# Cross-attention prologue: a new order for 67 uses of a four-buffer PSUM ring, with two V low halves moved from VectorE to GpSimd

## Chip, core and metric

The kernel runs on one core of a Trainium2 chip. The metric is the device time of one execution in microseconds (us). Before the change, three runs gave 931.72 us as the median (931.35 to 935.99).

## What is computed

```python
x   = x + cross_attention(layernorm(x), ctx)   # x 1024x128, ctx 6404x96, 8 heads of 64
# q = xn @ Wq, k = ctx @ Wk, v = ctx @ Wv, softmax(q k^T / 8) v, then @ Wo + bo
x   = x + ffn(layernorm(x))                    # one step of a gated cell (wf, wi, wc, wo, ...)
```

Nearly all work is attention: 1024 queries against 6404 keys for each of 8 heads. Matrix products use bf16 pairs: a value is kept as a high half (its bf16 rounding) and a low half (what the rounding left), and a product is the sum of high·high, high·low and low·high.

## The kernel before

**Main phase.** The work runs in 16 groups (8 heads times 2 halves of 512 queries), each of 26 steps of two key tiles of 128. A step is: scores on TensorE, exp on ScalarE (L918), the low half of the probabilities on GpSimd (`low_part`, L440), products with V on TensorE (L676 to L681). While group g runs, VectorE takes the maxima for group g+1 (L1098).

**Prologue.** Before that, everything that group 0 needs has to be made: the context turned so that channels lie on partitions (`context_turned`, seven groups of up to eight tiles, C0 to C6), the normalised x turned (X0, X1), the keys and queries of head 0 (K0 to K3, Q0, Q1), V for all 8 heads (51 tiles as 25 pairs and one single tile, V0 to V25) and the maxima over keys for group 0 (M0 to M25). The main phase begins when VectorE has reduced the partial maxima to `neg_max` (L1167). TensorE then spreads that over rows and ScalarE keeps it as `shift`.

**The ring.** Each of these 67 pieces passes through one of four PSUM buffers of two banks: `sc[0]`, `sc[1]`, `mx`, `accs`. The list `RING` is their order. Piece number n uses buffer n modulo 4, and TensorE may write it only when the piece four places earlier has been released (`turn`, which waits on `ring_free`). What releases a buffer depends on the piece:

- C, X, K, Q: ScalarE copies the high half out (`ring_hi`), then VectorE computes the low half and releases.
- M: VectorE reduces it to a maximum and releases.
- V whose number is in `BY_DVE`: ScalarE casts the high half into `V` (L867), then VectorE computes the low half (L1089) and releases.
- any other V: ScalarE casts the high half, then copies the whole pair as f32 to `prob` in SBUF (L874) and releases. GpSimd, which works from that copy, computes the low half (L394). `prob` has four places for this, so the copy of such a pair waits until GpSimd is done with the fourth such pair before it (`v_lo_pool`).

Each engine has its own instruction list and works strictly through it. The four lists (TensorE, ScalarE, VectorE, GpSimd) are written out by hand and must agree with `RING`. GpSimd's list also holds the layer norm of x (centre, square, inverse root, scale, in two halves), the halves of `Wo`, three products for the gates and some memsets of V's column of ones. The inverse root of the second half of x waits for VectorE's variance of it (L1019, L1021).

Of the kernel before, what the change touches and what calls it, by code (L numbers as in the profile page):

```python
# [16 lines left out]
DH = 64  # L17
# [138 lines left out]
def build(nc, x, ctx_768, Wq, Wk, Wv, Wo, xbo, wf, uf, bf, wi, ui, bi, wc, uc, bc, wo, uo, fbo, in_c, out):  # L156
    stack = ExitStack()
    with stack:
# [188 lines left out]
        def _(pool):  # L347
# [85 lines left out]
            for i in range(8, len(V_TILES)):  # L433
                if i not in BY_DVE:
                    v_low(i)
# [14 lines left out]
        def _(pe):  # L450
# [141 lines left out]
            v_products(0)  # L592
            x_turned(0)
            first_keys(0)
            first_queries(0)
            context_turned(3)
            v_products(1)
            v_products(2)
            first_max_pair(0)
            first_max_pair(1)  # L600
            context_turned(4)
            v_products(3)
            first_keys(1)
            x_turned(1)
            first_max_pair(2)
            first_max_pair(3)
            context_turned(5)
            v_products(4)
            first_queries(1)
            first_max_pair(4)  # L610
            first_max_pair(5)
            context_turned(6)
            v_products(5)
            first_keys(2)
            first_max_pair(6)
            first_max_pair(7)
            v_products(len(V_TILES) - 1)
            v_products(6)
            first_keys(3)
            v_products(7)  # L620
            for n in range(8, 24, 2):
                first_max_pair(n)
                first_max_pair(n + 1)
                v_products(n)
                v_products(n + 1)
            v_products(24)
# [193 lines left out]
        def _(act):  # L820
# [65 lines left out]
            v_high(0)  # L886
            x_high(0)
            first_keys_high(0)
            first_queries_high(0)
            context_high(3)  # L890
            v_high(1)
            v_high(2)
            context_high(4)
            v_high(3)
            first_keys_high(1)
            x_high(1)
            context_high(5)
            v_high(4)
            first_queries_high(1)
            context_high(6)  # L900
            v_high(5)
            first_keys_high(2)
            v_high(len(V_TILES) - 1)
            v_high(6)
            first_keys_high(3)
            for i in range(7, len(V_TILES) - 1):
                v_high(i)
# [91 lines left out]
        def _(dve):  # L999
# [109 lines left out]
            context_low(2)  # L1109
            x_low(0)  # L1110
            first_keys_low(0)
            first_queries_low(0)
            layer_norm_var(x_sq[:, QT:2 * QT, :], QT, 2 * QT, ln_step2, 0)
            context_low(3)
            first_max(0)
            first_max(1)
            context_low(4)
            first_keys_low(1)
            x_low(1)
            first_max(2)  # L1120
            first_max(3)
            context_low(5)
            first_queries_low(1)
            first_max(4)
            first_max(5)
            context_low(6)
            first_keys_low(2)
            first_max(6)
            first_max(7)
            v_low(len(V_TILES) - 1)  # L1130
            first_keys_low(3)
            for n in range(8, 24, 2):
                first_max(n)
                first_max(n + 1)
                for i in (n, n + 1):
                    if i in BY_DVE:
                        v_low(i)
# [158 lines left out]
```

## Time and profile before

| | |
|---|---|
| median of 3 runs | 931.72 us |
| profiled execution, its own time | 934.08 us |
| its span, first to last instruction | 932.3 us |
| outside the span | 1.8 us |
| `neg_max`, the end of the prologue | 85.57 us after the span's start |
| TensorE busy, whole span | 885.4 us (95%) |
| TensorE busy, 100 to 880 us | 772.72 of 780 us |

Times in the trace count from the start of the span. A duration is that of one instruction, and back-to-back instructions overlap a little, so the distance between two starts is the better measure of pace.

### The profile page before, as it was taken

Reading aid. Unit: us, or ns where it says so; the run is one execution under the profiler, and the core shown is the slowest. Engines: PE = TensorE matmul, PEld = TensorE weight load, DVE = VectorE, ACT = ScalarE, POOL = GpSimd, SP = SyncE. Lnnn points to the kernel's source line nnn. Section 1 sums busy time; section 2 is a strip of 40 time slices with the busy share of each in tenths; the row PEclk is TensorE's granted clock in tenths of the full one; section 3 lists DMA queues with packets and bytes.
Section 4 is the critical chain, followed back from the end, with each engine's and each line's share of the span. In section 5 each row is a group of like instructions: output and inputs, shape, how many; then the busy total and the mean of one; then the engine's idle time right before and its main releaser. Section 6 shows DMA issues by size and latency. Waiting matters only on the chain.

```text
span 932.3 us, 31440 instructions
## 1 busy us (share of the span) xinstructions
PE 885.4 (95%) x14413; PEld 535.0 (57%) x14413; DVE 604.6 (65%) x637; ACT 705.6 (76%) x795; POOL 822.4 (88%) x464
## 2 busy tenths in 40 slices
PE   6787999999999999999999999999999999999984
PEld 3322665666656566666656666666566665666551
DVE  4676767666666766676766667676666666674414
ACT  5677878878777878787787778787887877787853
POOL 6656998999999998999999989999899999999980
PEclk9889999999999999999999999999999999999997
DMA  8000000000000000000000000000000000000000
GB/s 206 1 1 1 2 2 2 2 3 2 2 2 2 2 2 3 2 2 2 2 2 3 2 2 2 3 2 3 2 2 2 2 2 2 26 2 2 2 2 23
DMA packets 8012, 7.86 MB, mean 8 GB/s; under 512 B 1416, under 2 KB 6792, under 8 KB 7880
## 3 DMA queue, kind: packets, MB, share of 16 engines
q1 hardware_dynamic: 7448, 4.67, 2.0%
q8 instruction: 113, 1.85, 0.8%
q10 hardware_dynamic: 432, 1.18, 0.4%
q14 instruction: 19, 0.16, 0.1%
HBM read 5.33 MB, written 0.52 MB: 6 GB/s over the span
## 4 chain that ended last, share of the span: by engine, by line
PE 69%; POOL 17%; DVE 8%; ACT 4%; issue 1%; DMA 1%; DVEq 0%; ACTq 0%; POOLq 0%
PE sc L642 21%; POOL prob_lo L440 17%; PE accs L676 10%; PE mx L518 9%; PE accs L678 8%; PE accs L681 8%; DVE part_max L1098 4%; PE sc L662 4%; PE accs L502 2%; ACT V L867 2%; PE accs L504 1%; PE accs L506 1%; ACT prob L918 1%; DVE V L1089 1%; ACT prob L874 1%
## 5 line engine op out<-in xcount | busy, mean ns | idle before, releaser
L440 POOL TENSOR_TENSOR prob_lo<-prob 128x1024 bf16<-128x1024 f32 (+1 forms) x416 | 763.2, 1865 | 54.7 <-ACT prob L918 52.4
L1098 DVE TENSOR_REDUCE part_max<-mx 128x1 f32<-128x1024 f32 x363 | 443.8, 1223 | 223.3 <-PE mx L518 222.8
L918 ACT ACTIVATE prob<-sc 128x1024 f32<-128x1024 f32 (+1 forms) x416 | 396.9, 1006 | 139.0 <-PE sc L662 139.0
L676 PE MATMUL accs<-V,prob 128*128 128x65 bf16 x3264 | 306.2, 193 | 10.6 <-POOL prob_lo L440 8.4
L678 PE MATMUL accs<-V,prob 128*128 128x64 bf16 x3264 | 304.2, 194 | 0.0
L676 PEld LDWEIGHTS accs<-V,prob 128*128 128x128 bf16 x3264 | 228.0, 98 | 65.9 <-issue 33.6
L642 PE MATMUL sc<-q_hi,K 64*128 64x512 bf16 (+1 forms) x1664 | 245.3, 373 | 0.0
L678 PEld LDWEIGHTS accs<-V,prob 128*128 128x128 bf16 x3264 | 232.3, 97 | 0.0
L681 PE MATMUL accs<-V,prob_lo 128*128 128x65 bf16 x3264 | 231.2, 193 | 0.0
L936 ACT CAST sc<-shift 128x1024 f32<-128x1024 bf16 x192 | 188.4, 981 | 6.1
L642 PE MATMUL sc<-q_lo,K 64*128 64x512 bf16 (+1 forms) x832 | 156.5, 373 | 0.0
L681 PEld LDWEIGHTS accs<-V,prob_lo 128*128 128x128 bf16 x3264 | 154.3, 97 | 0.0
L518 PE MATMUL mx<-K,q_hi 64*128 64x512 bf16 x850 | 148.7, 358 | 2.8 <-DVE part_max L1098 1.3
L642 PEld LDWEIGHTS sc<-q_hi,K 64*128 64x128 bf16 x1664 | 79.7, 95 | 71.6 <-issue 1.8
L518 PEld LDWEIGHTS mx<-K,q_hi 64*128 64x128 bf16 x850 | 39.6, 93 | 97.6 <-DVE part_max L1098 63.5
L662 PE MATMUL sc<-shift,ones 64*128 64x512 bf16 x448 | 85.2, 377 | 0.0
L642 PEld LDWEIGHTS sc<-q_lo,K 64*128 64x128 bf16 x832 | 40.6, 94 | 47.9 <-issue 0.6
L394 POOL TENSOR_TENSOR V<-prob,V 128x1024 bf16<-128x1024 f32 x18 | 37.2, 2071 | 22.1 <-ACT prob L874 22.1
L662 PEld LDWEIGHTS sc<-shift,ones 64*128 64x128 bf16 x448 | 21.9, 94 | 28.3 <-ACT shift L928 3.2
L858 ACT CAST K<-accs 128x512 bf16<-128x512 f32 (+1 forms) x49 | 27.2, 555 | 14.1 <-PE accs L506 14.1
L1099 DVE TENSOR_REDUCE part_max<-mx 128x2 f32<-128x528 f32 x31 | 22.0, 709 | 19.0 <-PE mx L518 19.0
L1053 DVE TENSOR_TENSOR K<-accs,K 128x512 bf16<-128x512 f32 (+1 forms) x49 | 31.5, 642 | 0.0
(232 smaller groups left out, 520.3 us busy)
## 6 DMA issues: line engine op xcount, KB each, us to landing
V<-in_ctx_dram ACTq DMA_DIRECT2D x3, 384.0 KB, 6.7
V<-in_ctx_dram SPq DMA_DIRECT2D x3, 384.0 KB, 8.5
V<-in_x_dram SPq DMA_DIRECT2D x2, 256.0 KB, 7.3
K<-in_L_xattn_Wo_dram SPq DMA_DIRECT2D x2, 256.0 KB, 9.5
ctx_lo<-in_x_dram SPq DMA_DIRECT2D x1, 512.0 KB, 4.8
V<-in_L_xattn_Wq_dram SPq DMA_DIRECT2D x1, 256.0 KB, 7.8
out_dram<-xnT_lo SPq DMA_DIRECT2D x1, 256.0 KB, 2.3
out_dram<-V SPq DMA_DIRECT2D x1, 256.0 KB, 2.3
```

The source lines that it names most:

```text
L394: pool.tensor_tensor(V4[:, t:t + 2, :, DH + 1:VW], prob[:, s:s + 2, :].rearrange("p a (h c) -> p a h c", h=HEADS), V4[:, t:t + 2, :, 0:DH] ...
L440: pool.tensor_tensor(prob_lo[:, s, :], prob[:, s, :], prob_hi[:, s, :], ALU.subtract).then_inc(lo_pool, 1)
L518: m = pe.matmul(b[:, a, i * n:(i + 1) * n], q_hi[rows, h % 2, q:q + P], K[rows, h % 2, 0, k:k + n], start=i == 0, stop=True, skip_group_ch ...
L642: m = pe.matmul(sc[step % 2][:, a, 0:n], K[half_rows(a), par, part, s * P:(s + 1) * P], q[half_rows(a), par, at:at + n], start=start, stop ...
L662: m = pe.matmul(sc[step % 2][:, a, :], ones[half_rows(a), :], shift[half_rows(a), g % 2, :], start=False, stop=step % 2 == 0, skip_group_c ...
L676: pe.matmul(acc4[:, qt, :], hi, V[:, off:off + DH + 1], start=t == 0 and qt == 0, stop=False, skip_group_check=True)
L678: pe.matmul(acc4[:, qt, 0:DH], hi, V[:, off + DH + 1:off + VW], start=False, stop=False, skip_group_check=True)
L681: m = pe.matmul(acc4[:, qt, :], prob_lo[:, at, qt * P:(qt + 1) * P], V[:, off:off + DH + 1], start=False, stop=True, skip_group_check=True)
L918: act.activation(p, sc[step % 2][:, :, 0:score_columns(step)], ACT.Exp, scale=SCALE).then_inc(p_ready, 1)
L936: act.copy(sc[step % 2][:, :, 0:n], rows).then_inc(seeded, 1)
L1053: dve.tensor_tensor(K[:, h % 2, 1, a:b], bank[:, 0:b - a], K[:, h % 2, 0, a:b], ALU.subtract).then_inc(bank_free, 1)
L1098: return dve.tensor_reduce(part_max[:, qts[0], piece:piece + 1], b[:, :, :], AX.XY, ALU.max)
```

## The change

The operations are the same but for two: V pairs 8, 10, 15 and 23 go from VectorE to GpSimd, and V pairs 11 and 24 go from GpSimd to VectorE. So VectorE computes 6 low halves of V (V11, V13, V18, V20, V24, V25), where it computed 8, and GpSimd 20, where it computed 18. All else is order: the context is turned nearly in one run (C3 to C6 by place 10 of the ring, where C6 stood at place 23), the first maximum comes later (place 16, was 10), K2, K3, X1 and Q1 come much later, and between maxima mostly one V pair stands where there were two. `RING` and the four lists change together.

```diff
-BY_DVE = [8, 10, 13, 15, 18, 20, 23, len(V_TILES) - 1]
-RING = ("C0 C1 C2 V0 X0 K0 Q0 C3 V1 V2 M0 M1 C4 V3 K1 X1 M2 M3 C5 V4 Q1 M4 M5 C6 V5 K2 M6 M7 V25 V6 K3 V7 M8 M9 V8 V9 "
-        "M10 M11 V10 V11 M12 M13 V12 V13 M14 M15 V14 V15 M16 M17 V16 V17 M18 M19 V18 V19 M20 M21 V20 V21 M22 M23 "
-        "V22 V23 V24 M24 M25").split()
+BY_DVE = [11, 13, 18, 20, 24, len(V_TILES) - 1]
+RING = ("C0 C1 C2 V0 K0 C3 C4 X0 C5 V1 C6 K1 Q0 V2 V25 V3 M0 V4 M1 M2 V5 M3 M4 V6 M5 V7 M6 M7 V8 M8 M9 V9 M10 V10 M11 "
+        "M12 V11 V12 M13 K2 V13 X1 V24 V14 M14 V15 M15 V16 M16 M17 V17 M18 Q1 K3 V18 M19 V19 M20 V20 V21 M21 V22 "
+        "M22 V23 M23 M24 M25").split()
...
             inverse_root(QT, 2 * QT, ln_step2, 0)
             normalise(1, ln_step2)
-            v_low(1)
-            v_low(2)
-            v_low(3)
-            pool.wait_ge(load_wo, 32)
-            pool.tensor_copy(Wo_hi[:, :], Wo_raw).then_inc(wo_hi, 1)
-            v_low(4)
-            pool.wait_ge(wo_hi, 1)
-            pool.tensor_tensor(Wo_lo[:, :], Wo_raw, Wo_hi[:, :], ALU.subtract).then_inc(wo_lo, 1)
-            v_low(5)
+            for i in range(1, 5):
+                v_low(i)
             pool.wait_ge(ring_full, full("C", GROUPS - 1))
             pool.memset(V4[:, 0:10, :, DH], 1.0).then_inc(ones_ready, 1)
             pool.wait_ge(pool_w, 3)
             pool.wait_ge(ln_step2, LN_STEPS)
-            pool.memset(V4[:, 30:WHOLE, :, DH], 1.0).then_inc(ones_ready, 1)
-            v_low(6)
-            v_low(7)
+            pool.wait_ge(load_wo, 32)
+            pool.tensor_copy(Wo_hi[:, :], Wo_raw).then_inc(wo_hi, 1)
+            for i in range(5, 8):
+                v_low(i)
+            pool.wait_ge(wo_hi, 1)
+            pool.tensor_tensor(Wo_lo[:, :], Wo_raw, Wo_hi[:, :], ALU.subtract).then_inc(wo_lo, 1)
+            v_low(8)
+            v_low(9)
             pool.wait_ge(load_g, 13 * 16)
...
-            for i in range(8, len(V_TILES)):
+            for i in range(10, len(V_TILES)):
+                if i == 13:
+                    pool.wait_ge(ring_full, full("X", 1))
+                    pool.memset(V4[:, 30:WHOLE, :, DH], 1.0).then_inc(ones_ready, 1)
                 if i not in BY_DVE:
                     v_low(i)
```

The first place is VectorE's list after the low half of the third context group, up to the first maxima. `ctx_lo`, `xnT_lo`, `K` and `q_lo` are the low halves of C, X, K and Q pieces, `stat` at L1019 and L1021 is the variance of the second half of x, and `part_max` is a maximum. Before:

```order
L1059 TENSOR_TENSOR ctx_lo<-mx,ctx_hi 96x1024
L1066 TENSOR_TENSOR xnT_lo<-sc,xnT_hi 128x512
L1072 TENSOR_TENSOR K<-sc,K 128x1024
L1078 TENSOR_TENSOR q_lo<-mx,q_hi 128x512
L1019 TENSOR_REDUCE stat<-V 128x4
L1021 TENSOR_SCALAR stat<-stat 128x4
L1059 TENSOR_TENSOR ctx_lo<-accs,ctx_hi 96x1024
L1098 TENSOR_REDUCE part_max<-mx 128x1
```

The same place after the change (the variance is now L1063 and L1065, V's low half L1133, the maximum L1142):

```order
L1103 TENSOR_TENSOR ctx_lo<-mx,ctx_hi 96x1024
L1116 TENSOR_TENSOR K<-sc,K 128x1024
L1103 TENSOR_TENSOR ctx_lo<-sc,ctx_hi 96x1024
L1103 TENSOR_TENSOR ctx_lo<-mx,ctx_hi 96x1024
L1110 TENSOR_TENSOR xnT_lo<-accs,xnT_hi 128x512
L1103 TENSOR_TENSOR ctx_lo<-sc,ctx_hi 96x1024
L1103 TENSOR_TENSOR ctx_lo<-mx,ctx_hi 96x384
L1116 TENSOR_TENSOR K<-accs,K 128x1024
L1122 TENSOR_TENSOR q_lo<-sc,q_hi 128x512
L1063 TENSOR_REDUCE stat<-V 128x4
L1065 TENSOR_SCALAR stat<-stat 128x4
L1133 TENSOR_TENSOR V<-mx,V 4x8x64
```

The variance of the second half of x moved behind four more context groups and the second keys; K1 moved ahead of the first maximum.

The second place is GpSimd's list from the low half of V0 to the last low half. L394 is a low half of a V pair, L352 the inverse root, L388 the scaling of x. Before:

```order
L394 TENSOR_TENSOR V<-prob,V 128x16x64
L352 TENSOR_TENSOR stat<-stat 128x4
L388 TENSOR_TENSOR V<-V,stat 128x512
L394 TENSOR_TENSOR V<-prob,V 128x16x64 x3
L418 CAST Wo_hi<-K 128x1024
L394 TENSOR_TENSOR V<-prob,V 128x16x64
L421 TENSOR_TENSOR Wo_lo<-K,Wo_hi 128x1024
L394 TENSOR_TENSOR V<-prob,V 128x16x64
L424 MEMSET V 128x80
L427 MEMSET V 128x160
L394 TENSOR_TENSOR V<-prob,V 128x16x64 x2
```

After:

```order
L394 TENSOR_TENSOR V<-prob,V 128x16x64
L352 TENSOR_TENSOR stat<-stat 128x4
L388 TENSOR_TENSOR V<-V,stat 128x512
L394 TENSOR_TENSOR V<-prob,V 128x16x64 x4
L417 MEMSET V 128x80
L421 CAST Wo_hi<-K 128x1024
L394 TENSOR_TENSOR V<-prob,V 128x16x64 x3
L425 TENSOR_TENSOR Wo_lo<-K,Wo_hi 128x1024
L394 TENSOR_TENSOR V<-prob,V 128x16x64 x2
L430 TENSOR_TENSOR K<-K 128x128 x3
L394 TENSOR_TENSOR V<-prob,V 128x16x64 x2
```

The inverse root still stands ahead of every V low half but the first; `Wo_hi` and `Wo_lo` come two and four V low halves later.

The third place is VectorE's list in the middle of the prologue, where V pairs and maxima alternate. Before:

```order
L1098 TENSOR_REDUCE part_max<-sc 128x1 x2
L1089 TENSOR_TENSOR V<-mx,V 128x16x64
L1098 TENSOR_REDUCE part_max<-sc 128x1 x2
L1089 TENSOR_TENSOR V<-mx,V 128x16x64
L1098 TENSOR_REDUCE part_max<-sc 128x1 x2
L1089 TENSOR_TENSOR V<-accs,V 128x16x64
```

After, from the maxima M8 on:

```order
L1142 TENSOR_REDUCE part_max<-sc 128x1
L1142 TENSOR_REDUCE part_max<-mx 128x1
L1142 TENSOR_REDUCE part_max<-sc 128x1
L1142 TENSOR_REDUCE part_max<-mx 128x1
L1142 TENSOR_REDUCE part_max<-accs 128x1
L1133 TENSOR_TENSOR V<-sc,V 128x16x64
L1142 TENSOR_REDUCE part_max<-mx 128x1
L1116 TENSOR_TENSOR K<-accs,K 128x1024
```

Before, a V low half stood after each pair of maxima; now the first full one comes after thirteen maxima, and the maxima go through all four buffers rather than mostly through the two `sc`.

## Rows read from the trace of the kernel before

**Rows 1.** The page: span, busy time, busy tenths and TensorE clock

```profile
span 932.3 us, 31440 instructions
PE 885.4 (95%) x14413; PEld 535.0 (57%) x14413; DVE 604.6 (65%) x637; ACT 705.6 (76%) x795; POOL 822.4 (88%) x464
PEclk9889999999999999999999999999999999999997
```

**Rows 2.** Windows: stretch, then busy us of each engine, granted clock, DMA

```profile
15.38:85.60 70.22, 58.13 (x286) 22.72 (x284) 51.14 (x52) 50.63 (x56) 45.42 (x30) 0.91 0.07 11
...
100.00:880.00 780.00, 772.72 (x13477) 480.11 (x13475) 524.64 (x546) 614.42 (x691) 728.51 (x398) 1.00 0.01 3
```

**Rows 3.** Timeline at the prologue's end: start us, us, engine, line, operation

```profile
85.57 0.18 DVE L1167 TENSOR_REDUCE neg_max<-part_max 128x4 bf16<-128x28 f32 x1
...
88.66 1.02 ACT L918 ACTIVATE prob<-sc 128x1024 f32<-128x1024 f32 x1 [1.67 <-PE sc L662]
...
89.76 3.75 POOL L440 TENSOR_TENSOR prob_lo<-prob 128x1024 bf16<-128x1024 f32 x2 [2.81 <-ACT prob L918]
```

**Rows 4.** Chain that ended last (start us, us): a half-clock V pair, a VectorE-lowered pair

```profile
46.76 0.54 PE accs L584
...
49.43 0.97 PE sc L518 x4
...
54.95 0.39 PE mx L584
...
56.45 1.04 ACT V L867
...
57.51 1.23 DVE V L1089
...
58.79 0.39 PE mx L584
```

**Rows 5.** Timeline: one GpSimd-lowered pair on ScalarE, and the buffer's next use

```profile
35.27 1.03 ACT L867 CAST V<-accs 128x1024 bf16<-128x1024 f32 x1 [1.31 <-PE accs L586]
...
36.19 1.01 ACT L874 COPY prob<-accs 128x1024 f32<-128x1024 f32 x1
37.09 0.60 ACT L849 CAST q_hi<-sc 128x512 bf16<-128x512 f32 x1
37.26 0.53 PE L475 MATMUL accs<-ident,V 128*96 128x128 f32 x3 [0.83 <-ACT prob L874]
```

**Rows 6.** Timeline: two maxima, from TensorE to VectorE

```profile
22.88 0.39 PE L518 MATMUL mx<-K,q_hi 64*128 64x512 bf16 x2
...
23.31 1.23 DVE L1098 TENSOR_REDUCE part_max<-mx 128x1 f32<-128x1024 f32 x1
...
24.45 1.21 DVE L1098 TENSOR_REDUCE part_max<-accs 128x1 f32<-128x1024 f32 x1
```

**Rows 7.** Timeline: TensorE's pace, two V pairs in a row at the full clock

```profile
78.60 0.39 PE L584 MATMUL mx<-Wv_hi,ctx_hi 96*128 96x512 bf16 x1 [0.54 <-DVE V L1089]
...
79.90 0.38 PE L584 MATMUL accs<-Wv_hi,ctx_hi 96*128 96x512 bf16 x1
```

**Rows 8.** Timeline: VectorE's variance, and GpSimd's V low halves behind it

```profile
21.25 0.68 DVE L1019 TENSOR_REDUCE stat<-V 128x4 f32<-128x512 f32 x1
...
24.30 4.11 POOL L394 TENSOR_TENSOR V<-prob,V 128x1024 bf16<-128x1024 f32 x2
```

**Rows 9.** Timeline: GpSimd's other work in the prologue

```profile
31.05 1.04 POOL L418 CAST Wo_hi<-K 128x1024 bf16<-128x1024 f32 x1
...
39.31 2.13 POOL L421 TENSOR_TENSOR Wo_lo<-K,Wo_hi 128x1024 bf16<-128x1024 f32 x1
...
53.50 1.28 POOL L432 TENSOR_TENSOR K<-K 128x128 f32<-128x128 f32 x3
```

**Rows 10.** Windows of the stretches at the half clock, same columns

```profile
31.40:34.80 3.40, 3.40 (x13) 1.96 (x12) 3.39 (x4) 1.01 (x1) 0.68 (x1) 0.51 0.00 0
45.10:51.90 6.80, 6.80 (x23) 1.82 (x22) 4.14 (x6) 4.14 (x5) 2.54 (x3) 0.50 0.00 0
```

More of the change, by code:

```diff
@@ L592, in _ @@
             v_products(0)
+            first_keys(0)
+            context_turned(3)
+            context_turned(4)
             x_turned(0)
[L594 removed]
+            context_turned(5)
+            v_products(1)
+            context_turned(6)
+            first_keys(1)
             first_queries(0)
[L596 to L597 removed]
             v_products(2)
+            v_products(25)
+            v_products(3)
             first_max_pair(0)
+            v_products(4)
@@ L615, in _ @@
             first_max_pair(6)
             first_max_pair(7)
-            v_products(len(V_TILES) - 1)
-            v_products(6)
-            first_keys(3)
[L620 to L626, printed above, removed]
+            v_products(8)
+            first_max_pair(8)
+            first_max_pair(9)
+            v_products(9)
@@ new lines, in _ @@
+            first_max_pair(10)
+            v_products(10)
+            first_max_pair(11)
+            first_max_pair(12)
+            v_products(11)
+            v_products(12)
+            first_max_pair(13)
+            first_keys(2)
+            v_products(13)
+            x_turned(1)
+            v_products(24)
+            v_products(14)
+            first_max_pair(14)
+            v_products(15)
+            first_max_pair(15)
+            v_products(16)
+            first_max_pair(16)
@@ L627, in _ @@
+            first_max_pair(17)
+            v_products(17)
+            first_max_pair(18)
+            first_queries(1)
+            first_keys(3)
+            v_products(18)
+            first_max_pair(19)
+            v_products(19)
+            first_max_pair(20)
+            v_products(20)
+            v_products(21)
+            first_max_pair(21)
+            v_products(22)
+            first_max_pair(22)
+            v_products(23)
+            first_max_pair(23)
             first_max_pair(24)
@@ L886, in _ @@
             v_high(0)
+            first_keys_high(0)
+            context_high(3)
+            context_high(4)
             x_high(0)
-            first_keys_high(0)
+            context_high(5)
+            v_high(1)
+            context_high(6)
+            first_keys_high(1)
             first_queries_high(0)
-            context_high(3)
-            v_high(1)
             v_high(2)
-            context_high(4)
+            v_high(25)
             v_high(3)
-            first_keys_high(1)
-            x_high(1)
-            context_high(5)
-            v_high(4)
-            first_queries_high(1)
[L900 to L904, printed above, removed]
-            first_keys_high(3)
-            for i in range(7, len(V_TILES) - 1):
-                v_high(i)
+            v_high(4)
+            v_high(5)
+            v_high(6)
+            v_high(7)
+            v_high(8)
+            v_high(9)
+            v_high(10)
+            v_high(11)
+            v_high(12)
+            first_keys_high(2)
+            v_high(13)
+            x_high(1)
+            v_high(24)
+            v_high(14)
+            v_high(15)
+            v_high(16)
+            v_high(17)
+            first_queries_high(1)
+            first_keys_high(3)
+            v_high(18)
+            v_high(19)
+            v_high(20)
+            v_high(21)
+            v_high(22)
+            v_high(23)
             def exp_step(step):
@@ L1109, in _ @@
             context_low(2)
+            first_keys_low(0)
+            context_low(3)
+            context_low(4)
             x_low(0)
-            first_keys_low(0)
+            context_low(5)
+            context_low(6)
+            first_keys_low(1)
             first_queries_low(0)
             layer_norm_var(x_sq[:, QT:2 * QT, :], QT, 2 * QT, ln_step2, 0)
-            context_low(3)
+            v_low(25)
             first_max(0)
             first_max(1)
-            context_low(4)
-            first_keys_low(1)
-            x_low(1)
             first_max(2)
             first_max(3)
-            context_low(5)
-            first_queries_low(1)
             first_max(4)
             first_max(5)
-            context_low(6)
-            first_keys_low(2)
             first_max(6)
             first_max(7)
-            v_low(len(V_TILES) - 1)
-            first_keys_low(3)
[L1132 to L1137, printed above, removed]
+            first_max(8)
+            first_max(9)
+            first_max(10)
+            first_max(11)
+            first_max(12)
+            v_low(11)
+            first_max(13)
+            first_keys_low(2)
+            v_low(13)
+            x_low(1)
+            v_low(24)
+            first_max(14)
+            first_max(15)
+            first_max(16)
+            first_max(17)
+            first_max(18)
+            first_queries_low(1)
+            first_keys_low(3)
+            v_low(18)
+            first_max(19)
+            first_max(20)
+            v_low(20)
+            first_max(21)
+            first_max(22)
+            first_max(23)
             first_max(24)
```

13 lines of the change are left out of this document (3 added, 10 removed).

## The prediction, on record before the kernel ran

> **What bounds the kernel now.** I began with the page: TensorE is busy 95% of the span and its clock row drops to 8 tenths only in the second and third slice and to 7 in the last [rows 1]. The windows then split the span: from 100 to 880 us TensorE is busy 772.72 of 780 us, but from 15.38 us to the end of the prologue at 85.6 us no engine is: of 70.2 us TensorE has 58.1, VectorE 51.1, ScalarE 50.6, GpSimd 45.4 [rows 2]. The main phase is not touched by the change. It begins at `neg_max`, 85.57 us; the first exp follows 3.09 us later and GpSimd's first low part 4.19 us after `neg_max` [rows 3]. So a shorter prologue should move the whole rest, us for us, and the question is only when `neg_max` comes.
>
> The chain of waits through the prologue zigzags: a V pair on TensorE, its cast on ScalarE, its low half on VectorE, then TensorE again in the same buffer. One turn is 54.95, 56.45, 57.51, 58.79, or 3.84 us [rows 4]. That is no engine's load. It is the latency of one piece through one buffer, with the next piece already due. The order of the ring decides how often this latency is exposed, so the change has to be costed by following the new order.
>
> **The step lengths.** All are differences of starts. TensorE: 1.30 us from a V pair to the next piece [rows 7]; 1.50 from its start to its cast [rows 4]; 0.43 from a maximum's matmuls to VectorE [rows 6], and I take 0.22 of TensorE for it, a sixth of a V pair. ScalarE: 0.92 from cast to copy, 0.90 from copy to the next work, so 1.82 for a pair that goes to GpSimd and 0.92 for one that doesn't; the buffer is free 1.07 after the copy starts [rows 5]. VectorE: starts 1.06 after the cast, and its buffer is free 1.28 later [rows 4]; maxima follow each other at 1.14 [rows 6]. Context and key pieces cost like VectorE-lowered V pairs; X and Q pieces about 0.55 on ScalarE (their cast is 0.60 [rows 5]) and as much on VectorE. GpSimd: 2.05 for a V low half (two in 4.11), and 3.05 from VectorE's variance to the first V low half behind inverse root and scaling [rows 8]. Its extras: `Wo_hi` 1.04, `Wo_lo` 2.13, the three gate products 1.28 [rows 9]; for the two memsets of V's ones I take 1.2.
>
> **Moved V lows.** Two more pairs go to GpSimd: ScalarE +2 x 0.90 = +1.8 us, VectorE -2 x 1.14 = -2.3 us, GpSimd +2 x 2.05 = +4.1 us. A buffer is held 1.50 + 0.92 + 1.07 = 3.49 us instead of 3.84. None of it lies on one path, so it only enters through the walk.
>
> **The walk, first part.** V0 is cast at 15.4 as before. K0 goes next on TensorE; this stretch was at half clock before too, so I keep that: its cast at 18.0. C3, C4, X0 follow on ScalarE at 18.9, 19.8, 20.7. C5 waits for K0's buffer, released by VectorE at 19.06 + 1.28 = 20.3, and is cast at 21.4; V1 at 23.0; C6 24.8; K1 25.2; Q0 26.1; V2 26.9; V3 29.2; V4 31.0. VectorE meanwhile: K0, C3, C4, X0, C5 in a row from 19.1 to 24.2, C6 25.3, K1 26.3, Q0 27.4, and only then the variance, at 28.0 (it was at 21.25 [rows 8]). First maximum at 29.9, where before it stood at 23.31 [rows 6]. But V4 is cast 4.3 us earlier than before (35.27 [rows 5]): the before order had turned the context in pieces and paid for half-clock TensorE there.
>
> **The walk, second part, V4 to V10.** Per V pair 1.5 maxima. ScalarE needs 1.82, VectorE 1.5 x 1.14 = 1.7, TensorE 1.3 + 0.33 = 1.63. ScalarE is the limit and the buffers come free in time: V5 32.9, V6 34.9, V7 36.7, V8 38.6, V9 40.7. Now GpSimd. Its inverse root waits for the late variance, V1's low half starts at 28.0 + 3.05 = 31.1, and then the list has no gap: V4 done at 39.3, `Wo_hi`, V5 done at 42.5, V6 44.6, V7 46.6. The copy of V9 needs V5's place in `prob`: it waits from 41.6 to 42.5. The copy of V10 needs V6's: 44.6. This costs the order about 1.1 us, and it is the only place where GpSimd's lateness reaches another engine: V11 is cast at 45.5, V12 at 47.1.
>
> **Third part, V13 to the end.** Here K2, X1, Q1, K3 and four VectorE-lowered pairs come in, and the turn of 3.84 us shows again. Casts: V13 50.1, V24 51.9, V14 53.2, V15 55.0, V16 56.8, V17 58.7, V18 62.2, V19 63.7, V20 66.0, V21 67.3, V22 69.2, V23 71.0. VectorE takes M23 at 71.1, M24 and M25 (short ones) by 73.5, and `neg_max` at 73.7. Check by load: from V4's cast, ScalarE has 21 casts, 16 copies and four other pieces, 21 x 0.92 + 16 x 0.90 + 2.4 = 36.1 us, so it could end at 67.1; the walk ends its last copy at 73.0, 86% packed. No engine is asked for more than it can do.
>
> GpSimd's end: 31.1 + 19 x 2.05 + 1.04 + 2.13 + 1.28 + 1.2 = 75.7. Its first low part in the main phase is due at 73.7 + 4.2 = 77.9 by [rows 3], so 2.2 us are left. So the 4.1 us of the two moved pairs cost nothing there as long as GpSimd is no more than 2.2 us later than in the walk; from then on each us costs one.
>
> **The sum.** 85.57 - 73.7 = 11.9 us. I add back 0.3 for switches between kinds of piece on TensorE, which I left out: 11.6. Against the profiled execution, 934.08 - 11.6 = 922.5 (span 920.7, and 1.8 outside). That execution was 2.36 us above the median of the runs; against the median: 931.72 - 11.6 = 920.1.
>
> **Rivals.** (A) *TensorE falls to half clock again in the new prologue.* Before, it stood at half clock in 31.4 to 34.8 and 45.1 to 51.9 [rows 10], after stretches with gaps, and a V pair then took 49.43 - 46.76 = 2.67 us [rows 4] instead of 1.30. In my walk TensorE has no gap longer than 1.5 us between 20 and 70 us, so I expect the full clock. If the same 10.2 us come back, at most half, 5.1 us, is lost; some of it falls on TensorE's idle fifth, so 3 to 5: 923 to 925. By the Trainium skill (TensorE: Matmul & The Clock Gate, A second HAM failure mode: psum-queue depth-cycling) a kernel that cycles PSUM buffers has many short idle gaps and its clock goes up and down between bursts; that rule speaks for this rival, and the trace agrees for the middle of the old prologue. Against it: from 52 us on the old ring cycled the same way.
>
> (B) *GpSimd becomes the bound.* If the variance comes 3 us later than my 28.0 or its list has holes, V9 and V10 wait as much longer and the first low part is late by 3 - 2.2 us. Both do not add: about 3 us lost, 923.
>
> (C) *No gain.* My walk starts each piece when its last wait ends, with no slip anywhere. Over the stretch from 15.4 us ScalarE was busy 50.6 of 70.2 us, 72% [rows 2]; with the two more copies it has 52.4 us, which my walk fits into 73.7 - 15.4 = 58.3 us, 90%. If the new order packs no better than the old one, it takes 52.4 / 0.72 = 72.8 us, `neg_max` comes at 88.2, and the time is 931.7 + 2.6 = 934.3, within 0.5% of before. For it speaks that 90% leaves little room for anything I did not see. Against it: the old 72% includes the stretches at half clock, and the new order has each wait of 3.84 us beside other pieces.
>
> (D) *Slower.* TensorE at half clock for most of the prologue. Its V pairs then need 2.67 and with 1.2 maxima about 3.2 us each; the 21 pairs from V4, at 31 us, take 67 us, `neg_max` comes at about 101, 15 us later than before: 947. It decides from the point at which two thirds of the 50 us before `neg_max` are at half clock: 11.6 us have to be eaten and 4.7 more for 0.5%, 16.3 in all, and each us at half clock costs at most half a us. The old trace had 10.2 us of it.
>
> That the change does not do what it says is excluded: the instruction lists show the new order.
>
> **Chances.** My forecast, 8.5 to 14 us gained: 68%. A: 14%. B: 8%. C or another failure of packing: 6%. D: 4%. Faster by over 0.5% (below 927.1; 0.5% is about what this kernel's measurement can tell), from the first three: 90%; within, from C: 6%; slower, from D: 4%. The likeliest case spans 917.5 to 923.5. The range must leave out no more than 20%: 917.0 to 925.0, which takes in A and B, and below it a walk that was too slow by 3 us, part of which can come from where half-clock stretches fall at the start of the main phase.
>
> **What would show it.** Right: `neg_max` at 72 to 76 us; the variance near 28 and GpSimd nearly without idle from 29 to 76; V9's copy released by a GpSimd low half; clock 1.00 from 20 to 70 us; first low part of the probabilities released by ScalarE's exp, not by GpSimd's own backlog; 100 us onward unchanged at the same pace. Wrong: half-clock windows between 20 and 70 us (A, D); `prob_lo` starting at once after the last V low half (B); VectorE or ScalarE idle over 30% of 30 to 73 us (C).

## The result: about 0.85% faster, seven tenths of what was forecast

Six runs of the changed kernel gave 924.71 us as the median (923.55 to 926.13), beside 933.78 us (931.35 to 935.99) for six runs of the kernel before. The ratio is 0.9916, with a 95% interval of 0.9891 to 0.9942. A second comparison, with 11 runs against 34, gave 0.9913 (0.9887 to 0.9939), 924.68 against 932.83 us. So the change gains about 8 us. Forecast was 920.1 us and a gain of 11.6 us, a ratio of 0.9875, which lies outside both intervals: the direction was right, the size too large.

The page of the changed kernel, with the rows that answer to [rows 1]:

```profile
span 922.1 us, 31410 instructions
...
PE 881.2 (96%) x14381; PEld 535.1 (58%) x14413; DVE 602.6 (65%) x635; ACT 706.9 (77%) x797; POOL 825.6 (90%) x466
...
PEclk8999999999999999999999999999999999999997
```

The clock row shows 8 tenths in the first slice only, no longer in the second and third. The profiled execution took 923.93 us at a mean granted clock (the clock that TensorE was granted, as a share of the full one) of 0.989; the profiled execution of before had 934.08 us at 0.985. The windows, with the columns of [rows 2]:

```profile
15.38:75.00 59.62, 55.42 (x285) 23.13 (x286) 48.87 (x49) 51.91 (x58) 48.09 (x32) 0.95 0.09 13
...
100.00:880.00 780.00, 769.72 (x13412) 478.95 (x13438) 519.98 (x540) 613.47 (x690) 728.81 (x399) 1.00 0.01 3
```

The work of 70.2 us now fits into about 60. ScalarE, with two more copies, is busy 51.91 of 59.62 us, 87% where it was 72%. From 100 us on TensorE is as busy as before, 98.7% against 99.1%. The timeline at the end of the prologue, which answers to [rows 3]:

```profile
75.23 0.18 DVE L1226 TENSOR_REDUCE neg_max<-part_max 128x4 bf16<-128x28 f32 x1
...
78.19 1.02 ACT L962 ACTIVATE prob<-sc 128x1024 f32<-128x1024 f32 x1 [1.63 <-PE sc L690]
79.29 3.75 POOL L441 TENSOR_TENSOR prob_lo<-prob 128x1024 bf16<-128x1024 f32 x2 [2.31 <-ACT prob L962]
```

`neg_max` comes at 75.23 us, 10.34 us earlier. The two profiled executions differ by 934.08 - 923.93 = 10.15 us, so in this pair the prologue's gain does reach the end, us for us: behind `neg_max` come 848.7 us in the one and 848.5 us in the other. GpSimd's first low part was released by ScalarE's exp after 2.31 us of idle time. It had finished its backlog; the forecast margin was 2.2 us.

In the walk each piece starts when its last wait ends, so it can be checked start by start. ScalarE's timeline, one line for each stretch of the walk:

```profile
18.21 1.01 ACT L872 CAST K<-sc 128x1024 bf16<-128x1024 f32 x1 [0.78 <-PE sc L507]
20.07 1.01 ACT L862 CAST ctx_hi<-sc 96x1024 bf16<-96x1024 f32 x1 [0.85 <-PE sc L476]
...
32.24 1.01 ACT L895 CAST V<-sc 128x1024 bf16<-128x1024 f32 x1
...
43.78 1.01 ACT L902 COPY prob<-accs 128x1024 f32<-128x1024 f32 x1 [0.48 <-POOL V L394]
...
51.52 1.03 ACT L895 CAST V<-sc 128x1024 bf16<-128x1024 f32 x1 [0.29 <-PE sc L587]
...
67.54 1.03 ACT L895 CAST V<-mx 128x1024 bf16<-128x1024 f32 x1 [0.19 <-PE mx L587]
...
72.47 1.07 ACT L895 CAST V<-accs 128x1024 bf16<-128x1024 f32 x1
```

| | K0 | C3 | V4 | V9's copy | V13 | V20 | V23 | `neg_max` |
|---|---|---|---|---|---|---|---|---|
| walk, us | 18.0 | 18.9 | 31.0 | 42.5 | 50.1 | 66.0 | 71.0 | 73.7 |
| trace, us | 18.21 | 20.07 | 32.24 | 43.78 | 51.52 | 67.54 | 72.47 | 75.23 |
| difference | 0.2 | 1.2 | 1.2 | 1.3 | 1.4 | 1.5 | 1.5 | 1.5 |

The error arises between K0 and C3 and is then carried to the end; the 55 us of walk behind C3 add only 0.3 on balance. The starts between these columns scatter a little more: from C3 on every difference lies between 1.2 us and 1.9 us (C4 and X0). The windows of the changed kernel say what happened there:

```profile
14.40:17.80 3.40, 3.40 (x16) 0.99 (x13) 1.98 (x3) 1.93 (x2) 2.44 (x3) 0.52 1.24 186
17.80:21.20 3.40, 3.40 (x17) 2.96 (x16) 1.31 (x2) 2.02 (x2) 2.89 (x2) 0.50 0.55 83
21.20:72.00 50.80, 48.58 (x249) 18.95 (x249) 43.13 (x42) 45.51 (x52) 40.75 (x26) 1.00 0.00 1
```

The same stretches in the kernel before:

```profile
14.40:17.80 3.40, 3.40 (x15) 1.64 (x15) 1.98 (x3) 2.42 (x3) 2.52 (x3) 0.50 1.23 188
17.80:21.20 3.40, 3.14 (x22) 1.80 (x19) 2.39 (x3) 2.41 (x4) 2.69 (x2) 1.00 0.53 80
```

TensorE stood at the half clock (1.2 GHz) until 21.2 us. The walk had it there only for K0 and put C3 and C4 right behind, at the pace of the full clock (2.4 GHz), to which the kernel before had come back at 17.8 us. After 21.2 us the changed kernel kept the full clock through the rest of the prologue. At the very start the clock column is no guide: it reads 1.00 there, but eight transposes take 1.91 us at 5.64 us, as long as at the half clock (1.94 us at 18.09 us); at the full clock they take 1.08 us (in the next profile, at 9.88 us). What follows relies on it only from the first V pair on, at about 14 us, where the matmuls' own durations agree with it (0.38 us at the full clock, 0.63 at the half).

GpSimd's list shows the other wait that the walk had placed (in this list `Wo_hi` stands one V low half later than before and `Wo_lo` three, not two and four):

```profile
30.20 1.02 POOL L352 TENSOR_TENSOR stat<-stat 128x4 f32<-128x4 f32 x1 [9.52 <-DVE stat L1065]
...
32.30 8.16 POOL L394 TENSOR_TENSOR V<-prob,V 128x1024 bf16<-128x1024 f32 x4
...
41.66 6.13 POOL L394 TENSOR_TENSOR V<-prob,V 128x1024 bf16<-128x1024 f32 x3
...
70.85 6.13 POOL L394 TENSOR_TENSOR V<-prob,V 128x1024 bf16<-128x1024 f32 x3 [0.97 <-ACT prob L902]
```

It waits 9.52 us for the late variance, is then nearly without a gap for 40 us, and catches up by 70.

### The profile page after: what moved, and what is told of

It reads as the page before. It is cut to its first block, busy times and chain, and to the rows that moved or that the text cites. A ratio compares the mean times of both kernels' runs of the same rounds, so it can differ in the third digit from the quotient of the medians.

```text
span 922.1 us, 31410 instructions
## 1 busy us (share of the span) xinstructions
PE 881.2 (96%) x14381; PEld 535.1 (58%) x14413; DVE 602.6 (65%) x635; ACT 706.9 (77%) x797; POOL 825.6 (90%) x466
## 4 chain that ended last, share of the span: by engine, by line
PE 70%; POOL 19%; DVE 7%; ACT 3%; issue 1%; DMA 1%; DVEq 0%; ACTq 0%; POOLq 0%
PE sc L670 21%; POOL prob_lo L441 17%; PE accs L704 10%; PE mx L519 9%; PE accs L706 8%; PE accs L709 8%; DVE part_max L1142 4%; PE sc L690 4%; PE accs L503 2%; POOL V L394 1%; PE accs L505 1%; PE accs L507 1%; ACT prob L962 1%; DVE o_norm L1244 1%; PE accs L743 1%
## 5 line engine op out<-in xcount | busy, mean ns | idle before, releaser
L1142 DVE TENSOR_REDUCE part_max<-mx 128x1 f32<-128x1024 f32 x368 | 450.1, 1223 | 223.6 <-PE mx L519 223.2
L704 PE MATMUL accs<-V,prob 128*128 128x65 bf16 x3264 | 306.2, 193 | 10.6 <-POOL prob_lo L441 8.4
L519 PE MATMUL mx<-K,q_hi 64*128 64x512 bf16 (+1 forms) x860 | 150.6, 359 | 2.8 <-DVE part_max L1142 1.3
L394 POOL TENSOR_TENSOR V<-prob,V 128x1024 bf16<-128x1024 f32 x20 | 41.0, 2077 | 1.0 <-ACT prob L902 1.0
```

What stands on the lines that cost most here:

```text
L394: pool.tensor_tensor(V4[:, t:t + 2, :, DH + 1:VW], prob[:, s:s + 2, :].rearrange("p a (h c) -> p a h c", h=HEADS), V4[:, t:t + 2, :, 0:DH] ...
L519: m = pe.matmul(b[:, a, i * n:(i + 1) * n], q_hi[rows, h % 2, q:q + P], K[rows, h % 2, 0, k:k + n], start=i == 0, stop=True, skip_group_ch ...
L704: pe.matmul(acc4[:, qt, :], hi, V[:, off:off + DH + 1], start=t == 0 and qt == 0, stop=False, skip_group_check=True)
L1142: return dve.tensor_reduce(part_max[:, qts[0], piece:piece + 1], b[:, :, :], AX.XY, ALU.max)
```

## The experiments

Eleven experiments follow, two of them repeats of an unchanged kernel. The question was twofold: which part of the change gives the gain, and why the runs show 8 us where the profiled pair shows 10 and the forecast was 11.6. In the edits below, `...` stands for lines left out.

### The changed kernel again

No edit.

> The changed kernel once more, for a ratio of its own beside the other runs. Theory W (the order of the ring hides the latency of a piece; the walk's error was the half-clock stretch from 14.4 to 21.2 us): neg_max at 73.7 to 76 us, ratio 0.989 to 0.991. Rival N (the true gain is smaller than the one profiled pair shows, because the placing of half-clock stretches differs from run to run): ratio 0.992 or more while neg_max of the profile stays near 75.

```profile
76.51 0.18 DVE L1226 TENSOR_REDUCE neg_max<-part_max 128x4 bf16<-128x28 f32 x1
```

```profile
12.00:23.00 11.00, 9.31 (x37) 5.42 (x38) 4.68 (x6) 4.89 (x6) 7.83 (x6) 0.53 0.79 142
23.00:76.00 53.00, 49.39 (x257) 18.82 (x255) 44.47 (x45) 47.79 (x54) 43.45 (x27) 1.00 0.00 1
```

The first fence is the timeline, the second the windows. Ratio 0.9913 (0.9887 to 0.9939). The same program had 10 us at the half clock at its start this time, and `neg_max` came 1.3 us later than in the first profile, half a us beyond what theory W allowed; the ratio lies between W's range and N's. Behind `neg_max` this execution took 927.78 - 76.51 = 851.3 us, 2.6 us more than the first one. So the placing of half-clock stretches varies from run to run for one and the same kernel.

### The kernel before again

No edit.

> The kernel before once more, unchanged, for a second profile. Theory C (its prologue's length depends on where half-clock stretches fall, and they fall differently from run to run): neg_max anywhere in 81 to 87 us, with the half-clock windows elsewhere than at 31.4 to 34.8 and 45.1 to 51.9, and earlier when there are fewer. Rival F (the placing is fixed by the kernel): the same windows and neg_max within 0.5 us of 85.57.

```profile
84.97 0.18 DVE L1167 TENSOR_REDUCE neg_max<-part_max 128x4 bf16<-128x28 f32 x1
```

```profile
27.00:44.00 17.00, 12.57 (x77) 5.30 (x76) 11.58 (x12) 11.12 (x14) 11.82 (x8) 1.00 0.01 1
44.60:51.00 6.40, 6.40 (x22) 1.66 (x20) 3.64 (x6) 4.14 (x5) 2.08 (x2) 0.50 0.00 0
```

Ratio 1.0015 (0.9987 to 1.0042), runs from 928.88 to 936.70 us. The stretch at 31.4 to 34.8 us of [rows 10] is gone, the one from about 45 on is there again. `neg_max` comes 0.6 us earlier: theory C, though the second stretch fell in the same place. That the first stretch had cost so little fits with TensorE waiting there in part: at the full clock it is busy 2.53 of these 3.40 us.

The timed runs say more. Each is recorded with its mean granted clock, and the 34 runs of the kernel before that stand beside the first set of experiments fall nearly in the order of it:

| mean clock | runs of before, us | runs of the changed kernel, us |
|---|---|---|
| 0.993 | 927.9 to 928.3 (5) | |
| 0.991 | 928.9 to 930.7 (7) | |
| 0.989 | 931.6 to 933.3 (6) | 923.6 to 923.9 (4) |
| 0.987 | | 924.5 to 924.9 (7) |
| 0.985 | 934.1 to 936.5 (4) | 926.1 to 926.5 (3) |
| 0.984 or less | 934.2 to 938.5 (12) | 925.9 and 927.8 (2) |

(One run of the changed kernel had 0.990 and 925.5 us.) At an equal clock the changed kernel is about 8 us shorter: 8.3 us at 0.989 and 7.9 us at 0.985 by the medians. The profiled pair compares 0.985 before with 0.989 after, and so shows 10.

### The kernel before with TensorE kept busy in two waits

```diff
+            def keep_busy(b, n):
+                for _ in range(n):
+                    pe.matmul(b, Wv_hi[:, 0:P], Wv_hi[:, :], start=True, stop=True)
...
             first_max_pair(3)
+            keep_busy(ring[use("X", 1)[0]][:, 1, :], 7)
             context_turned(5)
...
             v_products(len(V_TILES) - 1)
+            keep_busy(ring[use("V", 25)[0]][:, 1, :], 6)
             v_products(6)
```

> The kernel before with TensorE kept busy in its two waits ahead of the half-clock stretches: 7 matmuls of 512 columns (about 1.5 us) ahead of the context group C5, and 6 ahead of V6, into a bank that is free then. They add nothing to the result. Rival K (much of the gain of the change is that TensorE no longer falls to half clock in the middle of the prologue): clock 1.00 from 18 to 80 us and neg_max 3 to 5 us earlier, at 80.5 to 82.5, ratio 0.995 to 0.997. Theory W: the clock may stay up, but the latency of the pieces decides, neg_max earlier by less than 1.5 us, ratio above 0.998.

```profile
81.11 0.18 DVE L1173 TENSOR_REDUCE neg_max<-part_max 128x4 bf16<-128x28 f32 x1
```

```profile
15.00:81.00 66.00, 55.60 (x301) 22.28 (x299) 51.09 (x51) 50.52 (x56) 45.98 (x30) 1.00 0.08 13
81.00:92.00 11.00, 9.24 (x67) 3.62 (x68) 4.51 (x5) 5.55 (x6) 6.04 (x4) 0.56 0.01 2
```

With the full clock from 15 us to the end of the prologue `neg_max` comes 4.5 us earlier than in [rows 3], with the order of the ring unchanged: rival K, as far as the profile goes. The runs show less: ratio 0.9983 (0.9956 to 1.0010), 931.04 against 932.83 us, which lies in theory W's range. In this profile half of the difference was given back at once, since the start of the main phase, 81 to 92 us, ran at the half clock: 931.75 - 81.11 = 850.6 us after `neg_max`, against 934.08 - 85.57 = 848.5. Over all twelve runs the median of the mean clock was 0.990, where it was 0.989 for the kernel before, and at 0.989 both take 931 to 933 us. So the clock that the edit holds up in the prologue hardly raises that of the whole run.

### The same, and kept busy at the start

The kernel above, with the 24 and 16 small matmuls of the next experiment.

> The kernel before with TensorE kept busy in both middle waits (as in the earlier run that did so) and also at the start, by the 24 and 16 small matmuls. With the changed kernel so kept warm at the start it gives a pair without half clock in the prologue. Theory: neg_max 80.5 to 81.5, so that 7.5 to 8.5 us of the change's gain are the order itself and 2 to 4.5 us were the clock's; ratio 0.994 to 0.998. Rival: neg_max at 78 or less, so that the clock made half of the gain or more.

```profile
80.98 0.18 DVE L1179 TENSOR_REDUCE neg_max<-part_max 128x4 bf16<-128x28 f32 x1
```

Ratio 0.9982 (0.9960 to 1.0004), 930.89 against 934.21 us. The clock was 1.00 from 14 us to the end of the prologue, and `neg_max` came where it was expected. The ratio is just above the expected range. From 81 to 92 us the clock was 0.84 here, where it was 0.56 in the profile above, so that loss is not fixed by the edit.

### The changed kernel kept busy at the start

```diff
+            def keep_busy(n):
+                for _ in range(n):
+                    pe.matmul(accs[:, 1, 0:P], identb[:, :], identb[:, :], start=True, stop=True)
+
+            keep_busy(24)
             context_turned(0)
             context_turned(1)
             context_turned(2)
+            keep_busy(16)
```

> The changed kernel with 24 small matmuls (identity times identity, 128 columns) before the first context group and 16 between C2 and V0, where TensorE waits; they add nothing to the result. Theory W (the walk's 1.5 us error is the half-clock stretch from 14.4 to 21.2 us): clock 1.00 from 15 us on, M0 about 1.3 us earlier than in the changed kernel, neg_max at 73.3 to 74.3, ratio 0.987 to 0.9905. Rival L (that stretch is hidden, another latency made up the 1.5 us): neg_max stays at 75 to 76.5.

```profile
73.04 0.18 DVE L1232 TENSOR_REDUCE neg_max<-part_max 128x4 bf16<-128x28 f32 x1
...
75.05 1.94 ACT L968 ACTIVATE prob<-sc 128x1024 f32<-128x1024 f32 x2 [0.60 <-PE sc L696]
```

```profile
14.40:21.20 6.80, 6.29 (x48) 4.08 (x46) 4.99 (x6) 5.77 (x7) 5.46 (x4) 1.00 0.85 138
21.20:72.00 50.80, 47.74 (x244) 17.50 (x242) 42.87 (x43) 45.66 (x52) 42.90 (x27) 1.00 0.00 1
```

Ratio 0.9901 (0.9867 to 0.9935), 921.56 against 931.89 us. `neg_max` came 2.2 us earlier than in the changed kernel. That is slightly more than expected, and 0.7 us earlier than the walk, which had 3.4 us of half clock in it. With the stretch gone C3 is cast at 18.03 us and V4 at 30.01, 0.9 and 1.0 us ahead of the walk. So the walk's error was the half-clock stretch. Rival L falls. The 3 us between the medians, 921.56 and 924.7, are less sure than they look: the ratios, 0.9901 and 0.9913, differ by 1.1 us. At an equal mean clock the two kernels agree (923.5 us in the run at 0.989), so what the small matmuls bring is the clock: its median is 0.992 instead of 0.987.

The pair without half clock from 14 us to `neg_max` is 80.98 and 73.04: the order and the split are worth 7.9 us. The other 2.4 us of the profiled pair's 10.3 are the clock's: the kernel before lost 4.6 us to it (85.57 - 80.98) and the changed one 2.2 (75.23 - 73.04).

### The split of V lows alone, in the old order

```diff
-BY_DVE = [8, 10, 13, 15, 18, 20, 23, len(V_TILES) - 1]
+BY_DVE = [11, 13, 18, 20, 24, len(V_TILES) - 1]
...
+            v_low(24)
             first_max(24)
             first_max(25)
```

> The kernel before with the new BY_DVE alone: ring order as before, V pairs 8, 10, 15 and 23 lowered by GpSimd, 11 and 24 by VectorE. Theory W: a buffer is held 3.49 us instead of 3.84 in some turns, so neg_max comes 0 to 1.5 us earlier, at 84 to 85.6, ratio 0.998 to 1.000. Rival S (the gain is that of the moved V lows): most of the 10.3 us, neg_max below 79, ratio below 0.993.

```profile
86.89 0.18 DVE L1168 TENSOR_REDUCE neg_max<-part_max 128x4 bf16<-128x28 f32 x1
```

Ratio 1.0020 (0.9991 to 1.0049). `neg_max` is 1.3 us later, not 0 to 1.5 us earlier, in a profile whose half-clock stretches fall elsewhere (0.82 from 12 to 31 us and 0.84 from 31 to 52, where the kernel before has 0.91 and 0.76). Rival S, as worded for the old order, falls. The small gain of theory W is not seen; the runs can't tell its sign.

### The new order with the old split, nearly

```diff
-BY_DVE = [11, 13, 18, 20, 24, len(V_TILES) - 1]
+BY_DVE = [8, 10, 13, 15, 18, 23, 24, len(V_TILES) - 1]
```

> The changed kernel's ring order with eight V low halves on VectorE again (8, 10, 13, 15, 18, 23, 24, 25; pair 24 stays there because GpSimd takes its pairs in their numbers' order). Theory W: VectorE gets 2.3 us more, in stretches where it is 90% busy, so neg_max comes 1.5 to 3 us later than in the changed kernel, at 76.7 to 78.2, ratio 0.991 to 0.994. Rival S: neg_max near 83 or later, ratio 0.997 or more.

```profile
72.44 1.22 DVE L1046 TENSOR_REDUCE part_max<-sc 128x1 f32<-128x1024 f32 x1 [0.92 <-PE sc L521]
74.16 1.23 DVE L1046 TENSOR_REDUCE part_max<-mx 128x1 f32<-128x1024 f32 x1 [0.50 <-PE mx L521]
77.38 1.23 DVE L1037 TENSOR_TENSOR V<-accs,V 128x1024 bf16<-128x1024 f32 x1 [2.00 <-ACT V L833]
78.52 1.22 DVE L1046 TENSOR_REDUCE part_max<-sc 128x1 f32<-128x1024 f32 x1
...
81.08 0.18 DVE L1092 TENSOR_REDUCE neg_max<-part_max 128x4 bf16<-128x28 f32 x1
```

Ratio 0.9975 (0.9947 to 1.0003), in the range of rival S, with `neg_max` between W's range and S's. `neg_max` is 4.6 us later than in that profile of the changed kernel which had the same 10 us of half clock at its start (76.51), where 1.5 to 3 were expected; the runs at a mean clock of 0.989 give the same, 928.0 and 928.4 against 923.6 to 923.9 us. Moving two low halves is thus worth more than half of the gain, but only in this order: the split alone gives nothing, the order alone 2 us by the medians (930.61 against 932.83, which the interval can't tell from none) and 3.8 us at a mean clock of 0.989, both together 8. From M22 to `neg_max` it takes 81.08 - 74.16 = 6.92 us here, and 75.23 - 70.89 = 4.34 in the changed kernel (its M22 starts at 70.89, in the rows below), 2.6 us less; the other 2.0 us have built up before M22. The reason for the 2.6 stands in the rows: V23's low half is on VectorE's list again, which waits 2.00 us for its cast, and M23 to M25, that were nearly ready, wait behind it. The changed kernel's end:

```profile
70.89 1.23 DVE L1142 TENSOR_REDUCE part_max<-mx 128x1 f32<-128x1024 f32 x1
...
72.66 1.23 DVE L1142 TENSOR_REDUCE part_max<-sc 128x1 f32<-128x1024 f32 x1 [0.55 <-PE sc L519]
73.80 0.70 DVE L1143 TENSOR_REDUCE part_max<-sc 128x2 f32<-128x528 f32 x1
```

### V pairs two by two again

```diff
-... V3 M0 V4 M1 M2 V5 M3 M4 V6 M5 V7 M6 M7 V8 M8 M9 V9 M10 V10 M11 M12 V11 V12 M13 ...
+... V3 M0 M1 V4 V5 M2 M3 M4 V6 V7 M5 M6 M7 V8 V9 M8 M9 M10 M11 V10 V11 M12 M13 V12 ...
```

The four lists follow. The rest of the ring is treated in the same way, and the beginning up to V3, the places of the K, X and Q pieces relative to V, and the split stay as changed.

> The changed kernel with V pairs put two by two between the maxima again in places 16 to 63 of the ring, the beginning, the K, X, Q pieces and BY_DVE as changed. Theory W (single V pairs let ScalarE and VectorE work at once): neg_max 1.5 to 4 us later than in the changed kernel, 77 to 79.5, ratio 0.993 to 0.996. Rival R (the gain comes from the turned context and the later K and X pieces, not from this): within 0.7 us of the changed kernel, ratio 0.992 or less.

```profile
43.48 1.22 DVE L1046 TENSOR_REDUCE part_max<-accs 128x1 f32<-128x1024 f32 x1
48.23 1.22 DVE L1046 TENSOR_REDUCE part_max<-mx 128x1 f32<-128x1024 f32 x1 [3.53 <-PE mx L521]
...
84.24 0.18 DVE L1092 TENSOR_REDUCE neg_max<-part_max 128x4 bf16<-128x28 f32 x1
```

```profile
30.00:50.00 20.00, 14.90 (x67) 5.06 (x66) 13.31 (x15) 15.19 (x17) 18.19 (x12) 0.91 0.00 0
```

Ratio 1.0006 (0.9982 to 1.0029): the whole gain is gone. `neg_max` is 7.7 us later than the 76.51 of the profile with the same start, twice the most that was expected. Rival R falls: turning the context in one run and making K2, K3, X1, Q1 late gives, without the single V pairs, nothing that the runs can tell. In the window from 30 to 50 us VectorE is busy 13.31 of 20 us; in the changed kernel it is

```profile
30.00:50.00 20.00, 18.97 (x96) 6.31 (x94) 18.01 (x17) 18.31 (x21) 19.72 (x13) 1.00 0.00 0
```

18.01 of 20. With two V pairs in a row, VectorE runs out of maxima: it waits 3.53 us for one that stands behind V10 and V11 on TensorE's list. TensorE, with only 14.90 us of work in the window, also fell to the half clock for a stretch just there, which the expectation had not counted:

```profile
43.00:48.00 5.00, 4.59 (x14) 1.64 (x16) 1.70 (x2) 2.39 (x4) 5.00 (x4) 0.66 0.00 0
```

No run separates the waits from that stretch. An estimate: V10 starts on TensorE at 43.41 us, after a wait of 1.45 us, and the maximum behind V11 at 47.79; 4.38 us for two V pairs, which take 2 x 1.30 at the full clock [rows 7], so the stretch accounts for up to 1.8 of the 7.7 us. The runs agree that the clock is the smaller part: at 0.989 they take 931.2 to 931.7 us, 7.7 us more than the changed kernel.

### The variance taken early

```diff
             x_low(0)
+            layer_norm_var(x_sq[:, QT:2 * QT, :], QT, 2 * QT, ln_step2, 0)
             context_low(5)
...
             first_queries_low(0)
-            layer_norm_var(x_sq[:, QT:2 * QT, :], QT, 2 * QT, ln_step2, 0)
             v_low(25)
```

> The changed kernel with the variance of the second half of x taken right after the low half of X0 on VectorE, not after Q0. Theory G (GpSimd's late list makes the copy of V9 wait and costs about 1.1 us, and hides nothing else): inverse root near 25 us, no wait of a ScalarE copy for GpSimd, neg_max 0.7 to 1.3 us earlier than in the changed kernel at the same clock, 74.0 to 75.5, ratio 0.988 to 0.991. Rival H (VectorE, delayed by 0.9 us in its early list, or VectorE's own load takes the gain back): neg_max unchanged within 0.4 us or later.

```profile
25.37 1.02 POOL L352 TENSOR_TENSOR stat<-stat 128x4 f32<-128x4 f32 x1 [4.37 <-DVE stat L1065]
...
70.56 6.12 POOL L394 TENSOR_TENSOR V<-prob,V 128x1024 bf16<-128x1024 f32 x3 [1.35 <-ACT prob L902]
```

```profile
74.94 0.18 DVE L1226 TENSOR_REDUCE neg_max<-part_max 128x4 bf16<-128x28 f32 x1
```

Ratio 0.9923 (0.9898 to 0.9947). The inverse root comes 4.8 us earlier and no copy of ScalarE waits for GpSimd. But `neg_max` gains only 0.3 us at the same half-clock start: rival H. V4 is cast at 32.73, 0.5 us later than in the changed kernel, since the variance stands ahead of C5 on VectorE. From there to `neg_max` it takes 42.2 us instead of 43.0, which fits a wait for GpSimd that cost 0.8 us, of the 1.1 that the walk gave it. The ratio is just above theory G's range.

### Both edits, and TensorE kept busy before the main phase

The first kernel joins the small matmuls at the start with the early variance. The second adds this:

```diff
                 if block_n == 0:
+                    taken("M", 23)
+                    for _ in range(6):
+                        pe.matmul(ring[use("M", 23)[0]][:, 0, :], Wv_hi[:, 0:P], Wv_hi[:, :], start=True, stop=True)
                     for what in RING[-DEPTH:]:
                         taken(what[0], int(what[1:]))
```

> The changed kernel with both edits: small matmuls at the start and the variance of the second half of x taken early. If they add: neg_max 0.3 to 0.8 us earlier than with the small matmuls alone (73.04), 72.2 to 72.8, ratio 0.988 to 0.991. If VectorE's early list is now the limit: 73.0 or later.

> As the run before, and TensorE also kept busy while it waits for neg_max: 6 matmuls of 512 columns into the buffer of M23, when that is released. Theory: no half clock at the start of the main phase, first exp 2.6 to 3.0 us after neg_max instead of 2.96 to 3.1, and 0.5 to 1.5 us less in all: ratio 0.986 to 0.990. Rival: the six matmuls run into neg_max and cost as much as they save, ratio as in the run before within 0.001.

`warm_var` gave 0.9881 (0.9852 to 0.9911), 921.68 us, but its profile has `neg_max` at 73.74, 0.7 us later than with the small matmuls alone; a half-clock stretch came back near 15 to 19 us in spite of them. So the profile can't say whether VectorE's early list is the limit, and in the runs the two edits don't add measurably (921.68 against 921.56 us). `warm_main` gave 0.9865 (0.9837 to 0.9894), 920.75 against 934.21 us, and in its timeline

```profile
72.32 0.18 DVE L1235 TENSOR_REDUCE neg_max<-part_max 128x4 bf16<-128x28 f32 x1
...
74.26 1.94 ACT L971 ACTIVATE prob<-sc 128x1024 f32<-128x1024 f32 x2 [0.60 <-PE sc L696]
```

the first exp follows `neg_max` after 1.94 us, where it was 78.19 - 75.23 = 2.96 in the changed kernel and 3.20 in `warm_var`; 2.6 to 3.0 had been expected. But with the small matmuls at the start alone it was 75.05 - 73.04 = 2.01 us already, in a profile that happened to keep the full clock there, so the profiles don't show what the six matmuls bring. By the medians it is 0.9 us, in the expected 0.5 to 1.5. It is the fastest of all the kernels, and its six runs lie within 1.8 us of each other (919.35 to 921.11) at clocks of 0.991 to 0.994; the six of the changed kernel lie within 2.6 us, the 34 of the kernel before within 10.6 us. Its ratio is helped by the 17 runs beside it, whose median was 934.21 us.

## Why the prediction was right or wrong

**What bounds the kernel: right.** The pace of the main phase did not change and the gain in the prologue reached the end in the profiled pair (10.34 and 10.15 us). In other profiles 847.8 to 851.7 us follow `neg_max`, so us for us holds only when the clock behind `neg_max` is the same.

**The walk: right in mechanism, 1.5 us short.** The step lengths held on every stretch after 21 us. The step that was mis-sized is in the first part: "this stretch was at half clock before too, so I keep that" kept the half clock for K0 alone, at 2.6 us. It lasted over C3 and C4 as well, until 21.2 us in this profile and to about 23 us in the next one. Kept busy at the start, the kernel ended the prologue at 73.04 us, 0.7 us ahead of the walk, so the 0.3 us added for switches stood for nothing that the runs show. The term that was missing was the clock, a small form of rival A, which the prediction had looked for only in the middle.

**The sum: wrong, and the main cause of the miss.** The failed step is "85.57 - 73.7 = 11.9", carried over to "931.72 - 11.6 = 920.1": it took a gain against the profiled prologue of before and subtracted it from the median of three runs. That prologue held 10.2 us of half clock in its middle, and the median run of before is 1.3 us shorter than the profiled one (932.8 of 34 runs against 934.08), while the median run of the changed kernel is 0.75 us longer than its profiled one (924.68 against 923.93). Together this makes 2 us, so that 10.15 become the 8.1 that the runs show; the walk's 1.4 us (11.6 against the 10.15 and 10.34 of the profiles) are the rest of the gain. Of the 4.6 us between 920.1 and 924.7 the last 1.1 are the base: the median of three runs, 931.72, lay below that of 34. What the runs show in place of 11.6 us is 8: 7.9 us between the two prologues without half clock, 7.9 to 8.3 us between runs at an equal mean clock. The prediction had named the half-clock stretches of before as a loss, but had not asked whether another run of before would have them. That half-clock time differs between runs of one kernel is shown by the profiles of the repeated kernels. That the spread of the runs goes with it is shown by their mean clocks, from 0.993 at 927.9 us to 0.977 at 938.5 us; where in a timed run the half clock falls is not known.

**The moved V lows: hidden as forecast, but under-valued.** The 4.1 us of GpSimd's extra work were covered, with 2.31 us to spare for a forecast of 2.2. But the prediction gave the move no value of its own. In the new order it is worth 4.6 us, 2.6 of them because V23's low half no longer stands ahead of M23 on VectorE's list; in the old order it is worth nothing (a profile 1.3 us later, a ratio of 1.0020 that can't be told from 1).

**GpSimd's late list: right.** It was placed rightly (V9's copy waits for a GpSimd low half), and priced at 1.1 us where undoing it showed 0.8. The variance came at 29.24 us for a forecast of 28.0.

**Rivals.** A came true at the start of the prologue instead of in the middle. By the Trainium skill (TensorE: Matmul & The Clock Gate, A second HAM failure mode: psum-queue depth-cycling) a kernel that cycles PSUM buffers idles briefly so often that its clock goes up and down. The trace agrees in part: the kernel with V pairs two by two fell to the half clock once between 30 and 50 us (0.91 in the window), the changed one, which cycles the same buffers, kept 1.00. B, C and D did not occur: GpSimd was idle before its first low part, ScalarE was 87% packed against 90% in the walk, and no half clock stood between 21.2 and 72 us.

## What to carry to other kernels

When several engines hand pieces on through a few buffers in a fixed order, follow the order piece by piece with the distances between starts that the trace shows; here, behind one error of 1.2 us that was the clock's, all starts over the next 55 us came to within 0.7 us of the forecast, while the rival that went by ScalarE's busy share (C) missed the gain. In a case like this one alternate short and long pieces, so that the engine that only the short ones feed never runs dry, and keep late low halves off the list of the engine that ends the phase. Before a gain is subtracted from a median, look how much half-clock time each side's profile holds: it comes and goes between runs of one kernel, so compare prologues with the clock held up on both sides, and timed runs at an equal mean clock.

## What the runs showed of the hardware

- The granted clock moved the prologue of one kernel by 4.6 us (80.98 to 85.57) without any change of its order, and 34 timed runs of it spread over 10.6 us (927.89 to 938.49), nearly in the order of their mean clock (0.993 to 0.977).
- Matmuls that add nothing, 40 of 128 columns in TensorE's waits, shortened the changed kernel's prologue by 2.2 us and its median by 3 us (921.56 against 924.7; 1.1 us by the ratios), and raised the median of its mean clock from 0.987 to 0.992.
- A clock held up in one phase says nothing of the next: the kernel before, kept busy in its prologue, had 0.56 of the full clock between 81 and 92 us in one profile; kept busy at the start too, it had 0.84 there in another.
